# Weights of four stages loaded inside the norm ahead of each, x loaded in four parts, and cross-attention's weight cuts shared between ScalarE and VectorE

**Profile.** How to read it: one execution, slowest core, us unless ns; L and a number is a source line. 1 busy time by engine, 2 the same in 40 slices (tenths; PEclk the granted TensorE clock), 3 DMA queues, 4 the chain that set the end, 5 groups by cost and what they waited for, 6 DMA issues and landing times. The chain is left out here.

```text
span 2640.0 us, 61881 instructions
## 1 busy us (share of the span) xinstructions
PE 2220.4 (84%) x23706; PEld 1826.4 (69%) x23706; DVE 1535.9 (58%) x3219; ACT 1117.2 (42%) x2476; POOL 744.2 (28%) x713
## 2 busy tenths in 40 slices
PE   3899999999999998699972769935999997874795
PEld 2688888888888887466671647724999996562573
DVE  4577766767667775766656413354655655357534
ACT  1555655655565655355531023312444443242131
POOL 1122222222222221611121733312333332311542
PEclk7999999999999999889866989977999998996897
DMA  4100000000000000000009323342222221006234
GB/s 150 30 20 18 17 17 18 21 21 17 17 20 18 17 21 2 25 2 2 2 2 304 110 89 100 104 147 67 68 62 67 67 62 29 17 3 204 81 99 142
DMA packets 100338, 150.28 MB, mean 57 GB/s; under 512 B 16186, under 2 KB 68328, under 8 KB 97770
## 3 DMA queue, kind: packets, MB, share of 16 engines
q1 hardware_dynamic: 88746, 122.09, 16.0%
q0 software_dynamic: 10752, 25.25, 2.7%
q10 hardware_dynamic: 704, 1.05, 0.2%
HBM read 103.01 MB, written 49.47 MB: 58 GB/s over the span
## 5 line engine op out<-in xcount | busy, mean ns | idle before, releaser
L395 POOL TENSOR_TENSOR xm_cxl<-xm_cx,xm_cxh 128x512 fp32r<-128x512 f32 x64 | 81.6, 1276 | 656.1 <-ACT xm_cxh L567 656.1
L429 PE MATMUL xm_KA<-xa_wkvh,xm_cxh 128*128 128x512 f32 x512 | 212.1, 414 | 17.5 <-POOL xm_cxl L395 16.4
L628 ACT ACTIVATE xm_pr<-xm_sm,xm_neg 128x257 f32<-128x257 f32 x256 | 128.9, 505 | 217.3 <-DVE xm_neg L725 217.3
L429 PE MATMUL xm_KA<-xa_wkvh,xm_cxl 128*128 128x512 f32 x512 | 202.9, 396 | 0.0
L429 PE MATMUL xm_KA<-xa_wkvl,xm_cxh 128*128 128x512 f32 x512 | 202.6, 396 | 0.0
L2802 POOL TENSOR_TENSOR lm_cxl<-lm_cx,lm_cxh 128x512 fp32r<-128x512 f32 x64 | 82.6, 1290 | 254.9 <-DVE lm_cxh L3020 254.9
L764 DVE TENSOR_TENSOR xm_oT<-xm_S,xa_bv 128x512 f32<-128x512 f32 x64 | 44.2, 691 | 154.0 <-PE xm_S L539 154.0
L539 PE MATMUL xm_S<-xm_pT,xm_V 128*128 128x128 f32 x1024 | 128.8, 280 | 0.0
L390 POOL TENSOR_TENSOR xm_krs<-xm_kss,main_neg_half 128x8 f32<-128x8 f32 x64 | 104.7, 1636 | 80.3 <-DVE xm_kss L669 80.3
L429 PEld LDWEIGHTS xm_KA<-xa_wkvh,xm_cxh 128*128 128x128 f32 x512 | 97.0, 190 | 40.5 <-POOL xm_cxl L395 16.6
L539 PEld LDWEIGHTS xm_S<-xm_pT,xm_V 128*128 128x128 f32 x1024 | 120.9, 194 | 5.0 <-issue 4.0
(11 more groups left out here) (495 smaller groups left out, 6344.2 us busy)
## 6 DMA issues: line engine op xcount, KB each, us to landing
dram_f_rows<-r_blank SPq DMA_DIRECT2D x16, 1028.0 KB, 10.9
q_xg<-dram_f_rows SPq DMA_DIRECT2D x128, 128.5 KB, 2.1
xm_cx<-in_ctxT SPq DMA_DIRECT2D x64, 256.0 KB, 2.7
lm_cx<-in_ctxT SPq DMA_DIRECT2D x64, 256.0 KB, 3.2
lm_v<-dram_la_v_last SPq DMA_DIRECT2D x64, 136.0 KB, 3.3
r_w<-in_f_W SPq DMA_DIRECT2D x6, 1408.0 KB
q_back<-dram_f_outs SPq DMA_DIRECT2D x16, 512.0 KB, 4.4
q_back<-dram_f_outs SPq DMA_DIRECT2D x16, 256.0 KB, 3.8
```

The costliest lines, as they stand in the source:

```text
L395: pool.tensor_tensor(cxl[k][:, :, :], cx[k][:, :, :], cxh[k].bitcast(F32)[:, :, :], ALU.subtract).then_inc(cx_cut, 1)
L429: mm = pe.matmul(out, a, b, start=(i == 0), stop=(i == len(flat) - 1))
L628: act.activation(pr[:, j, :], sm[:, j, :], ACT.Exp, bias=neg[:, j:j + 1], accum_out=tot[:, j:j + 1]).then_inc(exp_out, 1)
```

**Starting point.**

| what | us |
|---|---|
| median of 3 runs | 2639.32 (2633.37 to 2640.12) |
| the profiled execution, its own time | 2641.75 |
| its span | 2640.0 |
| TensorE busy | 2220.4 (84%) |
| VectorE busy | 1535.9 (58%) |
| ScalarE busy | 1117.2 (42%) |
| mean granted TensorE clock | 0.914 of full speed |
| load of x issued; constants' first write behind it | 0.81; 9.49 |
| first norm: first statistics; last eviction ends | 10.61; 24.04 |
| cross-attention: first weight load issued; first instruction of its loop | 24.63; 52.76 |
| RWKV: norm starts; stage opens | 1058.89; 1072.72 |
| linear attention: norm starts; stage opens | 1781.71; 1795.95 |
| self-attention: norm starts; stage opens | 2227.30; 2242.12 |

**Task.**

```python
x = x + L0_xattn(layernorm(x), ctx)    # 16 heads, 4 kv heads, head 128, RMS norm of q and k, 257 keys
x = x + L0_attn(layernorm(x))          # RWKV-7 recurrence, 4 heads of 64
x = x + L0_ffn(layernorm(x))           # mixture of 16 experts, top 4, and a shared one
x = x + L1_xattn(layernorm(x), ctx)    # linear attention: relu(q Wqf), relu(k Wkf), 16 heads
x = x + L1_attn(layernorm(x))          # self-attention over the 32 tokens, 16 heads
x = x + L1_ffn(layernorm(x))           # 16 experts, top 2, and two shared ones

def layernorm(x, eps=1e-5):
    m = mean(x, -1); v = var(x, -1)
    return (x - m) / sqrt(v + eps)
```

**Change tried.** The four stages get the norm as an argument. Each allocates its weight tiles first and then calls the norm with a function that issues its loads on SyncE inside the norm's block; PSUM tiles and the rest are allocated behind it. x is loaded in four parts with a semaphore each, and the first norm waits for a part before the statistics of its four tiles. Linear attention's two clears of its feature weights go to GpSimd ahead of the norm's roots. In cross-attention's first block ScalarE makes the upper parts wkvh and wqh, and VectorE makes the rests between the steps of the key work: that of wkv first, those of the halves of wq while it would wait for GpSimd and TensorE.

```diff
@@ -119,12 +119,19 @@
         xn_ready = sc.sem("xn_ready")
         turned = sc.sem("turned")
         with nc.Block() as block:
+            if load:
+                @block.sync
+                def _(sp):
+                    load(sp)
+
             @block.vector
             def _(dve):
 
                 for h in range(2):
                     tiles = range(h * HALF, (h + 1) * HALF)
                     for t in tiles:
+                        if arrived and t % 4 == 0:
+                            dve.wait_ge(arrived[t // 4], 16)
                         dve.bn_stats(stats[:, t, :], x_sb[:, t, :]).then_inc(stats_done, 1)
                     for t in tiles:
                         dve.wait_ge(stats_done, t + 1)
@@ -142,6 +149,8 @@
 
             @block.gpsimd
             def _(pool):
+                if fill:
+                    fill(pool)
                 for h in range(2):
                     hs = slice(h * HALF, (h + 1) * HALF)
                     pool.wait_ge(veps_done, h + 1)
...
@@ -200,9 +209,6 @@
             kb = sc.sb("kb", [B, NKV, HD])
             sq = sc.sb("sq", [B, NKV, HD])
             ss = sc.sb("ss", [B, NKV])
-            pt = sc.pb("pt", [P, BLK])
-            pk = sc.pb("pk", [P, BLK])
-            pv = sc.pb("pv", [P, BLK])
             cl_loaded = sc.sem("cl_loaded")
             wq_loaded = sc.sem("wq_loaded")
             upper_ready = sc.sem("upper_ready")
@@ -212,24 +218,28 @@
             rs_ready = sc.sem("rs_ready")
             kn_ready = sc.sem("kn_ready")
             kT_ready = sc.sem("kT_ready")
+
+            def load(sp):
+                sp.dma_start(clT[:, :, :], ctx_lastT).then_inc(cl_loaded, 16)
+                for dst, src in ((wkv[:, :, 0:KVW], w["Wk"].rearrange("(h p) n -> p h n", p=P)),
+                                 (wkv[:, :, KVW:2 * KVW], w["Wv"].rearrange("(h p) n -> p h n", p=P)),
+                                 (bk[:, :], w["bk"].rearrange("(o n) -> o n", o=1).to_broadcast([P, KVW])),
+                                 (kn[:, :], w["kn_w"].rearrange("(p o) -> p o", o=1)),
+                                 (qn[:, :], w["qn_w"].rearrange("(p o) -> p o", o=1))):
+                    sp.dma_start(dst, src).then_inc(kv_w_loaded, 16)
+                sp.dma_start(wq[:, :, :], w["Wq"].rearrange("(h p) n -> p h n", p=P)).then_inc(wq_loaded, 16)
+                for dst, src in ((bv[:, :], w["bvT"]),
+                                 (bq[:, :], w["bq"].rearrange("(o n) -> o n", o=1).to_broadcast([P, QH * HD])),
+                                 (wo[:, :, :], w["Wo"].rearrange("(h p) n -> p h n", p=P))):
+                    sp.dma_start(dst, src).then_inc(w_loaded, 16)
+                for i in range(GQ):
+                    sp.dma_start(mask[i * SQ:(i + 1) * SQ, :], w["mask"][0, :, :]).then_inc(w_loaded, 16)
+
+            norm(load)
+            pt = sc.pb("pt", [P, BLK])
+            pk = sc.pb("pk", [P, BLK])
+            pv = sc.pb("pv", [P, BLK])
             with nc.Block() as block:
-                @block.sync
-                def _(sp):
-                    sp.dma_start(clT[:, :, :], ctx_lastT).then_inc(cl_loaded, 16)
-                    for dst, src in ((wkv[:, :, 0:KVW], w["Wk"].rearrange("(h p) n -> p h n", p=P)),
-                                     (wkv[:, :, KVW:2 * KVW], w["Wv"].rearrange("(h p) n -> p h n", p=P)),
-                                     (bk[:, :], w["bk"].rearrange("(o n) -> o n", o=1).to_broadcast([P, KVW])),
-                                     (kn[:, :], w["kn_w"].rearrange("(p o) -> p o", o=1)),
-                                     (qn[:, :], w["qn_w"].rearrange("(p o) -> p o", o=1))):
-                        sp.dma_start(dst, src).then_inc(kv_w_loaded, 16)
-                    sp.dma_start(wq[:, :, :], w["Wq"].rearrange("(h p) n -> p h n", p=P)).then_inc(wq_loaded, 16)
-                    for dst, src in ((bv[:, :], w["bvT"]),
-                                     (bq[:, :], w["bq"].rearrange("(o n) -> o n", o=1).to_broadcast([P, QH * HD])),
-                                     (wo[:, :, :], w["Wo"].rearrange("(h p) n -> p h n", p=P))):
-                        sp.dma_start(dst, src).then_inc(w_loaded, 16)
-                    for i in range(GQ):
-                        sp.dma_start(mask[i * SQ:(i + 1) * SQ, :], w["mask"][0, :, :]).then_inc(w_loaded, 16)
-
                 @block.gpsimd
                 def _(pool):
                     pool.wait_ge(ss_ready, 1)
@@ -254,30 +264,41 @@
 
                 @block.vector
                 def _(dve):
+                    def key_value_rest():
+                        dve.wait_ge(upper_ready, 1)
+                        dve.tensor_tensor(wkvl[:, :, :], wkv[:, :, :], wkvh.bitcast(F32)[:, :, :], ALU.subtract)
+
+                    def query_rest(c):
+                        dve.wait_ge(upper_ready, 2)
+                        dve.tensor_tensor(wql[:, c, :], wq[:, c, :], wqh.bitcast(F32)[:, c, :], ALU.subtract)
+
                     ch = Chain(dve, step)
+                    dve.wait_ge(kv_w_loaded, 5 * 16)
+                    key_value_rest()
                     dve.wait_ge(k_ready, 1)
-                    dve.wait_ge(kv_w_loaded, 5 * 16)
                     k3 = pk[0:B, :].rearrange("p (n c) -> p n c", n=NKV)
                     ch.link(dve.tensor_tensor(kb[:, :, :], k3, bk[0:B, :].rearrange("p (n c) -> p n c", n=NKV), ALU.add))
                     ch.link(dve.tensor_tensor(sq[:, :, :], kb[:, :, :], kb[:, :, :], ALU.mult))
                     ch.link(dve.tensor_reduce(ss[:, :], sq[:, :, :], AX.X, ALU.add))
                     dve.tensor_scalar(ss[:, :], ss[:, :], 1.0 / HD, RMS_EPS, ALU.mult, ALU.add).then_inc(ss_ready, 1)
+                    dve.wait_ge(wq_loaded, 16)
+                    query_rest(0)
                     dve.wait_ge(k_ready, 2)
                     dve.tensor_copy(vT_last[:, :, :], pv[:, 0:NKV * B].rearrange("p (n b) -> p n b", n=NKV))
                     dve.wait_ge(rs_ready, 1)
                     dve.tensor_tensor(kb[:, :, :], kb[:, :, :], ss[:, :].unsqueeze(2).to_broadcast([B, NKV, HD]), ALU.mult).then_inc(kn_ready, 1)
 
                     ch.link(dve.tensor_scalar(qn[:, :], qn[:, :], SCALE, None, ALU.mult))
+                    query_rest(1)
                     dve.wait_ge(kT_ready, 1)
                     dve.tensor_scalar(kT_last[:, :, :], pt[:, 0:NKV * B].rearrange("p (n b) -> p n b", n=NKV), kn[:, 0:1], None, ALU.mult)
 
-                    dve.tensor_copy(wkvh[:, :, :], wkv[:, :, :]).then_inc(upper_ready, 1)
-                    dve.wait_ge(wq_loaded, 16)
-                    dve.tensor_copy(wqh[:, :, :], wq[:, :, :]).then_inc(upper_ready, 1)
-                    dve.wait_ge(upper_ready, 1)
-                    dve.tensor_tensor(wkvl[:, :, :], wkv[:, :, :], wkvh.bitcast(F32)[:, :, :], ALU.subtract)
-                    dve.wait_ge(upper_ready, 2)
-                    dve.tensor_tensor(wql[:, :, :], wq[:, :, :], wqh.bitcast(F32)[:, :, :], ALU.subtract)
+                @block.scalar
+                def _(act):
+                    act.wait_ge(kv_w_loaded, 5 * 16)
+                    act.activation(wkvh[:, :, :], wkv[:, :, :], ACT.Copy).then_inc(upper_ready, 1)
+                    act.wait_ge(wq_loaded, 16)
+                    act.activation(wqh[:, :, :], wq[:, :, :], ACT.Copy).then_inc(upper_ready, 1)
 
         with scope(nc, "xm") as sc:
             cx = [sc.sb(f"cx{i}", [P, CH, SKM]) for i in range(2)]
...
@@ -808,6 +829,22 @@
         w2 = sc.sb("w2", [64, D])
         a2 = sc.sb("a2", [64, D])
         g2 = sc.sb("g2", [P, D])
+        prm_loaded = sc.sem("prm_loaded")
+        loaded = {n: sc.sem(f"loaded_{n}") for n in ("k", "low", "r", "v", "gate", "out")}
+
+        def load(sp):
+            sp.dma_start(prm[:, :, :], w["prm"].rearrange("(h p) n -> p h n", p=P)).then_inc(prm_loaded, 16)
+            for n, dst, src in (("k", W["Wk"][:, :, :], w["W_k"].rearrange("(h p) n -> p h n", p=P)),
+                                ("low", w1[:, :, :], w["w1"].rearrange("(h p) n -> p h n", p=P)),
+                                ("low", a1[:, :, :], w["a1"].rearrange("(h p) n -> p h n", p=P)),
+                                ("low", w2[:, :], w["w2"]), ("low", a2[:, :], w["a2"]),
+                                ("r", W["Wr"][:, :, :], w["W_r"].rearrange("(h p) n -> p h n", p=P)),
+                                ("gate", g1[:, :, :], w["g1"].rearrange("(h p) n -> p h n", p=P)), ("gate", g2[:, :], w["g2"]),
+                                ("v", W["Wv"][:, :, :], w["W_v"].rearrange("(h p) n -> p h n", p=P)),
+                                ("out", W["Wo"][:, :, :], w["W_o"].rearrange("(h p) n -> p h n", p=P))):
+                sp.dma_start(dst, src).then_inc(loaded[n], 16)
+
+        norm(load)
         head_ones = sc.sb("head_ones", [P, P])
         up_incl = sc.sb("up_incl", [P, P])
         up_strict = sc.sb("up_strict", [P, P])
...
@@ -911,21 +947,6 @@
```

(116 more changed lines are left out.)

**Outcome.** Faster: a run takes 1.4% less time than it did.

The changed kernel takes 2598.27 us (median of 4 runs, 2594.59 to 2605.39) against 2637.91 us before: ratio 0.9855, 95% interval 0.9827 to 0.9883. Ratios are estimated from all runs of both kernels, so they need not be those of the medians. The profiled execution has a span of 2592.9 us and a mean granted clock of 0.923. The profiled execution of the kernel before (2641.75 us) is longer than its median and that of the changed kernel (2594.59 us) is its shortest run, so the two traces lie 47.1 us apart where the medians lie 39.6 us apart.

A forecast was written before the change was run, and what follows sets the result against it. It took the kernel as held by waits for weights at four stage openings: 14 (cross-attention) + 2 (RWKV) + 14 (linear attention) + 5.4 (self-attention) = 35.4 us less, giving 2604 us, 8 in 10 between 2592 and 2615.

The forecast's parts named there:

- Cross-attention's head, forecast 14 us: Head and cross-attention: the inner loop, opening at 52.76 us before, opens near 39, so 14 us go.
- The block was put at 12 to 13 us: Cross-attention's first block, behind the norm: ScalarE's casts and VectorE's subtractions between the key work, 12 to 13 us instead of 27.5.
- The norm's block held open by SyncE: First norm: its block cannot end before its issues, the last near 25 us; if SyncE is not held, up to 6 us more go.
- The reason given, that the queue had no room: Head, before the change: SyncE was held issuing the masks until 42.30, 17.7 us after the first weight issue, the queue being full.
- Linear attention, forecast 14 us: Linear attention's opening: start waits behind the 24th issue; issues over 12.8 us fit within 14.2 us, so about 14 us go.
- Self-attention, forecast 5.4 us and perhaps 2 or 3 more: Self-attention's opening: the wait for wv goes, about 5.4 us; another 2 or 3 if TensorE starts warm behind the norm.
- RWKV, forecast 2 us: RWKV's opening: the 1.8 us wait for parameters goes, entered as 2; its first projection then waits for VectorE, not weights.
- The rival, a clock that gives 35 us back once the pauses go,: Whole kernel: TensorE granted about 1.5% less without pauses, giving 35 us back, 2639 us; chance of within 0.3%: 0.04.

**Why the prediction was right.**

It said 2604 us, faster, and 2598.3 us was measured: 39.6 us less where 35.4 were summed. What made the kernel faster is that three stages get to their first work sooner: in the traces cross-attention's stretch is 16 us shorter, linear attention's 13 to 14 us and self-attention's 9 to 10 us, in the two last because they no longer wait for weights behind their norms, and in cross-attention also because x comes in parts and the weight cuts are shared. In RWKV the wait went too, but no gain came of it. The head (the first norm and cross-attention) changed alone gave a ratio of 0.9950, linear attention and self-attention alone 0.9890, RWKV alone 1.0012; their product, 0.9852, is within these ratios' intervals the measured 0.9855. That the sum fell only 4 us short is in part luck: the 2 us put down for RWKV did not come, and 2 us more in the head and 3.6 more in self-attention, of which 2 or 3 had been named as possible, made up for them.

- **Cross-attention's head, forecast 14 us.** Its loop opens 15.3 us earlier (37.50 instead of 52.76), and the stretch to the next norm is 16.1 us shorter. Two parts of the opening can be read. The first matmul on the new weights comes 8.7 us earlier (23.94 instead of 32.62), as SyncE issues the loads from 4.40 us on and no longer behind the norm; what x in parts and the early issuing are worth each, no run separates. From that matmul to the loop it is 13.6 us instead of 20.1, as ScalarE makes the casts and VectorE subtracts in its waits; with all four cuts put back on VectorE behind the key work the loop opened 6.1 us later. The block was put at 12 to 13 us instead of 27.5; it took 13.7 (from 23.77 us) instead of 28.1 (from 24.63 us).
- **The norm's block held open by SyncE.** Forecast until 25 us, measured until 23.00. With the four mask loads issued behind the norm, the next block started at 18.85 us instead of 23.77 and the loop opened at 32.58 instead of 37.50. The loads had landed by then, so the change leaves 3.7 us at its own barrier; the other 1.2 us came from a norm that ended earlier in that trace. The reason given, that the queue had no room, is not seen in a trace. It fits that the same four issues took 13.59 us inside the norm and 4.29 us when issued 9.4 us later, so their length is not fixed by the masks themselves.
- **Linear attention, forecast 14 us.** 13.0 us in the changed kernel's trace, 14.1 with the two last stages changed alone. The stage issues 27 loads, not 24 (the wait counts 24 of them), over 13.1 us before and 13.9 us inside the norm, where 12.8 were put down. So it just fits: the issues end at 1767.89 us and the norm's last eviction at 1767.92. The first matmul is still released by the last small load and comes 1.3 us behind that eviction.
- **Self-attention, forecast 5.4 us and perhaps 2 or 3 more.** 9.0 us. The first matmul comes 14.84 us after the norm's start instead of 20.33, which is 5.5 us, and the first eight matmuls take 3.67 us instead of 6.64, which is 3.0. Keeping TensorE busy with 24 transposes during the old wait gave 3.70 us for the eight with the loads still late, and took the stretch from 150.84 to 147.45 us: that part is the clock, and it hangs on the idle time ahead of the first matmul. Its size varies: in two more traces with the loads late the eight took 6.46 and 5.09 us. The two parts are 8.5 of the 9.0 us.
- **RWKV, forecast 2 us: this step missed.** The wait for the parameters went, and the first matmul came 3.5 us earlier in the stage (17.15 instead of 20.64 us after the norm's start), but with this change alone the kernel took 2643.05 us against 2637.25, ratio 1.0012 (0.9997 to 1.0028). The step that failed is that the 1.8 us at the opening would reach the end. Later in the stage TensorE was granted less, 0.50 instead of 0.75 in a stretch where it is busy for 9 to 10 us in 10, and the stage took 317.4 us instead of 315.2. That its first matmul waits for VectorE said only that weights did not bind it, and nothing on the rest of the stage. A small loss is not ruled out: none of the ten runs took less than 2641.28 us, and of 15 runs of the kernel before eight took 2634.21 to 2637.25 us.
- **The 8.7 us of RWKV in the changed kernel's profile** are not shown to come from its loads. Two variants of the changed kernel with the same RWKV stage took 315.2 and 314.9 us for it, at a clock of 0.85 instead of 0.87. Why this execution drew 306.5 us is open; the changed kernel's own runs lie 11 us apart, and the shorter ones have the higher mean clock (0.923 at 2594.6 us, 0.919 at 2605.4).
- **The rival, a clock that gives 35 us back once the pauses go,** did not come: the mean granted clock rose from 0.914 to 0.923, and with the head alone changed the untouched stretches behind it kept theirs (0.85, 0.83, 0.95). In RWKV, with its loads alone moved, the clock did fall, from 0.85 to 0.84.

The Trainium skill, in "TensorE: Matmul & The Clock Gate", section "Part 1: The HAM clock gate", says that the array falls to its lower clock after idling, returns to the full one after sustained work, and that the point of change varies from run to run. The traces agree on all three. Self-attention's first eight matmuls took 6.64 us behind 6.79 us of idling and 3.67 us behind 1.32 us. In the kernel before the granted clock was 0.50 over the first 3.0 us of them, and the next eight, right behind, took 3.60 us. In three traces with 6.39 to 7.11 us of idling ahead the first eight took 5.09 to 6.64 us.

**What to carry to other kernels.**

A stage's weight loads belong in the block ahead of it, and what that gives is read at the stage's first instruction: the time from the stage's opening to the load that releases it, plus the half-rate start if TensorE idled in between. The issuing counts as well as the landing: where a block ends with all its engines, an issue that keeps SyncE holds every engine (3.7 us here), so what is needed last should be issued in a later block. A few microseconds saved at the opening of a stage whose clock swings need not reach its end; one profile of it is not enough to say.

**What the hardware showed that was not expected.**

- GpSimd's power of a 64x4 tile took 2.99 us while VectorE's 2048-element subtraction ran beside it (30.38 us, in the changed kernel), and 1.00 us with all the cuts put back on VectorE behind the key work, where VectorE ran only a 0.42 us copy from PSUM beside it. The kernel with the head alone changed and the one with the masks issued behind the norm show 2.99 us too, with the same subtraction beside it, and the kernels with cross-attention as before 1.00 us. In the changed kernel the subtraction ends at 32.51 us and the power 0.86 us later, at 33.37; VectorE then waits 0.56 us for it. The Trainium skill, in "SBUF — State Buffer", section "SBUF: two separate sides", says that a VectorE operation with two SBUF inputs and a GpSimd operation that reads SBUF hold their shared port pair in turn, each for a whole instruction; the trace agrees, as the subtraction had started first (30.22 us) and the power ends 0.86 us behind it, about its own length of 1.00 us.
- RWKV's stretch took 315.2 us before, 314.3 to 315.2 in four other traces (the head alone changed, linear attention and self-attention alone changed, and the changed kernel with the masks issued later or with the cuts put back), 313.1 with TensorE kept busy ahead of self-attention, 317.4 with RWKV's loads alone moved and 306.5 in the changed kernel, with the same work; the granted clock goes with it, from 0.84 at 317.4 us to 0.87 at 306.5. Why it differs is open.
- Four mask loads of 32 rows each kept SyncE for 13.59 us when issued behind 8 MB of other loads (an estimate from the tensors' sizes), and for 4.29 us when issued 9.4 us later, where SyncE's other loads of the head took 0.34 to 0.59 us each to issue.
